# Expert pages: the down product in five matmuls, tail additions on TensorE, three additions of a tile on GpSimd

### Which function is being tuned?

```python
scores = softmax(h @ gate_w.T)
topk_w, topk_idx = top_k(scores, 6)
for e in range(16):
    g = h @ w_gate[e].T
    u = h @ w_up[e].T
    out = silu(g) * u @ w_down[e].T
    y = y + cw[:, e:e + 1] * out          # cw: topk_w where e was chosen, else 0
x = x + layernorm(y)
```

### What does the change do?

The low half of the down weights' first chunk stays an array of its own. The second chunk has 48 rows; the host now writes them twice, at partitions 0 and 64, and the kernel puts the low half of the copy at 64 in place of its high half. `hid` is widened to 256 columns and GpSimd copies columns 128:176 to 192:240, so that one matmul over 128 partitions does two passes of the second chunk. The split of the weights is shared out anew between VectorE and GpSimd. In the pages stage three of the additions of a tile's parts move from VectorE to GpSimd. In the tail VectorE adds three parts to three, and TensorE adds the three sums in PSUM by matmuls with the identity.

```diff
-        wdn = [sb(f"wdn{z}", [P, E, 2, D], F32R) for z in "hl"]
+        wdn = sb("wdn", [P, E, 2, D], F32R)
+        wdn_lo = sb("wdn_lo", [P, E, D], F32R)
...
-        hid = sb("hid", [P, 2, F])
+        hid = sb("hid", [P, 2, 2 * P])
...
         @block.gpsimd (for each slot t, in this order)
                 if 0 <= t + 4 < E:
                     e = t + 4
                     pool.wait_ge(dn_hi, e + 1)
-                    pool.tensor_tensor(wdn[1][:, e], raw_dn[e % 3], wdn[0][:, e].bitcast(F32), ALU.subtract).then_inc(dn_lo, 1)
+                    pool.tensor_tensor(wdn_lo[:, e], raw_dn[e % 3][:, 0], wdn[:, e, 0].bitcast(F32), ALU.subtract).then_inc(dn_lo, 1)
+                    pool.wait_ge(gu_hi, e + 1)
+                    pool.tensor_tensor(wgu[1][:, e, 1], raw_gu[e % 3][:, 1], wgu[0][:, e, 1].bitcast(F32), ALU.subtract).then_inc(gu_last, 1)
+                if in_use(t, 1):
+                    n = t + 1
+                    pool.wait_ge(h_ok, n + 2)
+                    pool.tensor_copy(hid[:, n % 2, P + HALF:P + HALF + F - P], hid[:, n % 2, P:F]).then_inc(h_twice, 1)
                 if in_use(t, -1):
                     n = t - 1
                     pool.wait_ge(y_ok, n + 1)
...
+                for c, q in tiles_at(t):
+                    if 0 <= q < 3:
+                        if q == 0:
+                            pool.wait_ge(y6_in[c % 2], (c // 2 + 1) * DMA)
+                        k = y6[:, c % 2, q]
+                        pool.tensor_tensor(k, k, y6[:, c % 2, 3 + q], ALU.add).then_inc(added, 1)
...
         @block.vector
-                if gap == 1 and 0 <= q < 3:
-                    if q == 0:
-                        dve.wait_ge(y6_in[c % 2], (c // 2 + 1) * DMA)
-                    k = y6[:, c % 2, q]
-                    dve.tensor_tensor(k, k, y6[:, c % 2, 3 + q], ALU.add).then_inc(added, 1)
...
-                    dve.tensor_tensor(wgu[1][:, e], raw_gu[e % 3], wgu[0][:, e].bitcast(F32), ALU.subtract).then_inc(gu_lo, 1)
+                    dve.tensor_tensor(wgu[1][:, e, 0], raw_gu[e % 3][:, 0], wgu[0][:, e, 0].bitcast(F32), ALU.subtract).then_inc(gu_lo, 1)
+                    dve.wait_ge(dn_hi, e + 1)
+                    dve.tensor_tensor(wdn[HALF:, e, 1], raw_dn[e % 3][HALF:, 1], wdn[HALF:, e, 1].bitcast(F32), ALU.subtract).then_inc(dn_last, 1)
...
-            def tail_sum(h, j):
...
+            def tail_add(c):
+                a = late[c // 4][:, c % 4]
                 dve.wait_ge(late_in[c], DMA)
                 half = a[:, 0:3].rearrange("p k d -> p (k d)")
+                dve.tensor_tensor(half, half, a[:, 3:6].rearrange("p k d -> p (k d)"), ALU.add).then_inc(t_add, 1)
+            def tail_stats(c):
+                dve.wait_ge(t_ps, c + 1)
+                if c > 1:
+                    dve.wait_ge(t_step, c // 2 * 2 - 1)
+                dve.bn_stats(c_stats[:, c % 2], tail_bank(c)).then_inc(t_stat, 1)
...
         @block.tensor
-                    for c in range(2):
-                        rows = min(P, F - c * P)
-                        last = pe.transpose(ps_h[0:rows, c], hid[:, t % 2, c * P:c * P + rows], ident[:])
-                    last.then_inc(h_t, 1)
+                    pe.transpose(ps_h[:, 0], hid[:, t % 2, 0:P], ident[:])
+                    pe.wait_ge(h_twice, t + 1)
+                    pe.transpose(ps_h[:, 1], hid[:, t % 2, P:], ident[:]).then_inc(h_t, 1)
...
-                    for p, (a, z) in enumerate(PASSES):
-                        for c in range(2):
-                            last = pe.matmul(ps_y[:, n % 2], hT[a][:, n % 2, c], wdn[z][:, bass.ds(e_down, 1), c].rearrange("p e d -> p (e d)"),
-                                             start=(p == 0 and c == 0), stop=(p == 2 and c == 1))
-                    last.then_inc(y_ps, 1)
+                    pe.matmul(ps_y[:, n % 2], hT[0][:, n % 2, 0], w0, start=True, stop=False)
+                    pe.matmul(ps_y[:, n % 2], hT[0][:, n % 2, 1], w1, start=False, stop=False)
+                    pe.matmul(ps_y[:, n % 2], hT[0][:, n % 2, 0], w0_lo, start=False, stop=False)
+                    pe.matmul(ps_y[:, n % 2], hT[1][:, n % 2, 0], w0, start=False, stop=False)
+                    pe.matmul(ps_y[:, n % 2], hT[1][0:HALF, n % 2, 1], w1_hi, start=False, stop=True).then_inc(y_ps, 1)
...
+            for c in range(8):
+                pe.wait_ge(t_add, c + 1)
...
+                for k in range(3):
+                    last = pe.matmul(tail_bank(c), ident[:], late[c // 4][:, c % 4, k], start=(k == 0), stop=(k == 2))
+                last.then_inc(t_ps, 1)
```

More of the change, by code:

```diff
@@ L1238, in experts @@
         wgu = [sb(f"wgu{z}", [P, E, C, F2], F32R) for z in "hl"]
-        wdn = [sb(f"wdn{z}", [P, E, 2, D], F32R) for z in "hl"]
+        wdn = sb("wdn", [P, E, 2, D], F32R)
+        wdn_lo = sb("wdn_lo", [P, E, D], F32R)
         RAW = C * F2 + 2 * D
+        HALF = P // 2
         raw = [shared[:, j * RAW:(j + 1) * RAW] for j in range(3)]
@@ L1289, in experts @@
         h_ok = sem("h_ok")
+        h_twice = sem("h_twice")
+        dn_last = sem("dn_last")
+        gu_last = sem("gu_last")
         h_t = sem("h_t")
@@ L1301, in experts @@
         c_apply = sem("c_apply")
-        t_sum = sem("t_sum")
+        t_add = sem("t_add")
+        t_ps = sem("t_ps")
+        t_stat = sem("t_stat")
         t_step = sem("t_step")
@@ L1349, in pairs_at, with tail_bank @@
             return [(g, t - first) for g, first in enumerate(PAIR) if 12 <= t - first < 24]
+        def tail_bank(c):
+            return (ps_gu, ps_m)[c // 2 % 2][:, c % 2, 0:D]
         def in_use(t, ahead):
@@ L1363, in weight_load @@
                     sp.wait_ge(gu_lo, e - 2)
-                    sp.wait_ge(dn_lo, e - 2)
+                    sp.wait_ge(dn_last, e - 2)
+                    sp.wait_ge(gu_last, e - 2)
                 sp.dma_start(raw[e % 3], both_d[e]).then_inc(w_in[e % 3], DMA)
@@ L1491, in _ @@
                     n = t + 2
+                    if n == 0:
+                        act.wait_ge(h_ok, 1)
                     act.wait_ge(gu_ps, n + 1)
-                    act.activation(hid[:, n % 2], ps_gu[:, n % 2, 0:F], ACT.Silu).then_inc(silu_ok, 1)
+                    act.activation(hid[:, n % 2, 0:F], ps_gu[:, n % 2, 0:F], ACT.Silu).then_inc(silu_ok, 1)
                 if in_use(t, -1):
@@ L1521, in _ @@
                 for j in range(2):
-                    a = late[h // 2][:, h % 2 * 2 + j, 0]
-                    act.activation(a, a, ACT.Identity, bias=c_bias[:, j:j + 1], scale=c_rstd[:, j:j + 1]).then_inc(t_apply, 1)
+                    act.activation(late[h // 2][:, h % 2 * 2 + j, 0], tail_bank(2 * h + j), ACT.Identity, bias=c_bias[:, j:j + 1], scale=c_rstd[:, j:j + 1]).then_inc(t_apply, 1)
         @block.vector
@@ L1527, in _ @@
             dve.sem_inc(m_out, 2)
-            dve.memset(bank_h[:], 0.0).then_inc(h_ok, 1)
+            dve.memset(hid[:], 0.0).then_inc(h_ok, 1)
             dve.wait_ge(zeroed, 1)
@@ L1604, in _ @@
                     dve.wait_ge(w_in[e % 3], (e // 3 + 1) * DMA)
-                    dve.tensor_copy(wdn[0][:, e], raw_dn[e % 3]).then_inc(dn_hi, 1)
+                    dve.tensor_copy(wdn[:, e], raw_dn[e % 3]).then_inc(dn_hi, 1)
                     dve.wait_ge(gu_hi, e + 1)
-                    dve.tensor_tensor(wgu[1][:, e], raw_gu[e % 3], wgu[0][:, e].bitcast(F32), ALU.subtract).then_inc(gu_lo, 1)
+                    dve.tensor_tensor(wgu[1][:, e, 0], raw_gu[e % 3][:, 0], wgu[0][:, e, 0].bitcast(F32), ALU.subtract).then_inc(gu_lo, 1)
+                    dve.wait_ge(dn_hi, e + 1)
+                    dve.tensor_tensor(wdn[HALF:, e, 1], raw_dn[e % 3][HALF:, 1], wdn[HALF:, e, 1].bitcast(F32), ALU.subtract).then_inc(dn_last, 1)
                 gap(t, 3)
@@ L1611, in _ @@
                     dve.wait_ge(silu_ok, n + 1)
-                    a = hid[:, n % 2]
+                    a = hid[:, n % 2, 0:F]
                     dve.tensor_tensor(a, ps_gu[:, n % 2, F:F2], a, ALU.mult).then_inc(h_ok, 1)
@@ L1627, in _, with tail_mean @@
                     dve.tensor_scalar(words, words, 0, E - 1, ALU.max, ALU.min).then_inc(owner_ok, 1)
-            def tail_sum(h, j):
-                c = 2 * h + j
-                a = late[h // 2][:, h % 2 * 2 + j]
+            def tail_add(c):
+                a = late[c // 4][:, c % 4]
                 dve.wait_ge(late_in[c], DMA)
                 half = a[:, 0:3].rearrange("p k d -> p (k d)")
[L1635 to L1641, removed]
+                dve.tensor_tensor(half, half, a[:, 3:6].rearrange("p k d -> p (k d)"), ALU.add).then_inc(t_add, 1)
[4 more added lines that the diff above has]
+                dve.bn_stats(c_stats[:, c % 2], tail_bank(c)).then_inc(t_stat, 1)
+            def tail_mean(h):
+                dve.wait_ge(t_stat, 2 * h + 2)
+                if h:
+                    dve.wait_ge(t_step, 2 * h)
+                else:
+                    dve.wait_ge(c_apply, 24)
+                for j in range(2):
```

(38 more changed lines are left out.)

### Where does the old version spend its time?

The page is one execution under the profiler, slowest core; times in us unless marked ns, Lnnn a source line. Parts: engine busy times, 40 slices in busy tenths (PEclk is TensorE's granted clock), DMA queues, the critical chain, the costliest instruction groups (busy, mean ns, idle before and its releaser), DMA issues. The chain is left out here.

```text
span 2578.9 us, 49993 instructions
## 1 busy us (share of the span) xinstructions
PE 2418.3 (94%) x16944; PEld 2246.0 (87%) x16944; DVE 1800.7 (70%) x5081; ACT 1487.7 (58%) x3693; POOL 1137.7 (44%) x1414
## 2 busy tenths in 40 slices
PE   6999999999999999999999999999997899999993
PEld 6999999889898988888898889888987899889993
DVE  5776767776777777777777767767776755666665
ACT  3555555565555555565655555556554666666663
POOL 3333333335353534344444444343534655566443
PEclk9999999999999999999999999999999999999997
DMA  3422303022120202120111121111102755777765
GB/s 99 143 75 83 128 22 133 19 81 67 34 70 28 72 24 81 60 72 30 66 49 59 36 89 65 36 63 33 58 21 96 231 167 159 220 209 216 195 188 155
DMA packets 161781, 240.59 MB, mean 93 GB/s; under 512 B 48240, under 2 KB 122496, under 8 KB 161024
## 3 DMA queue, kind: packets, MB, share of 16 engines
q1 hardware_dynamic: 137184, 178.34, 22.5%
q0 software_dynamic: 24352, 59.05, 7.1%
HBM read 144.74 MB, written 96.07 MB: 93 GB/s over the span
## 5 line engine op out<-in xcount | busy, mean ns | idle before, releaser
L780 POOL TENSOR_SCALAR prob<-prob,rtotal 128x1024 f32<-128x1024 f32 (+7 forms) x512 | 384.8, 752 | 1091.8 <-DVE rtotal L979 1089.6
L1028 DVE TENSOR_TENSOR pTl<-ps_t,pTh 128x512 fp32r<-128x512 f32 (+3 forms) x768 | 410.4, 553 | 142.1 <-ACT pTh L905 139.4
L851 ACT ACTIVATE prob<-ps_s,least 128x1024 f32<-128x1024 f32 (+7 forms) x512 | 378.3, 739 | 144.7 <-DVE least L974 143.7
L905 ACT ACTIVATE pTh<-ps_t 128x512 fp32r<-128x512 f32 (+3 forms) x768 | 348.7, 490 | 79.4 <-PE ps_t L1169 79.2
L974 DVE CUSTOM_DVE_ANT_0 ps_s<-ps_s,mask 128x1024 f32<-128x1024 f32 (+7 forms) x512 | 387.1, 756 | 8.3 <-PE ps_s L1120 8.0
L1169 PE MATMUL ps_t<-ident,prob 128*128 128x128 f32 x2304 | 345.5, 276 | 33.3 <-DVE lg L249 13.8
L1132 PE MATMUL ps_w<-pTh,vh 128*128 128x256 f32 (+1 forms) x1280 | 354.7, 277 | 14.0 <-DVE pTl L1028 10.8
L1132 PE MATMUL ps_w<-pTh,vl 128*128 128x256 f32 (+1 forms) x1280 | 360.2, 281 | 0.0
L1132 PE MATMUL ps_w<-pTl,vh 128*128 128x256 f32 (+1 forms) x1280 | 358.5, 280 | 0.0
L1169 PEld LDWEIGHTS ps_t<-ident,prob 128*128 128x128 f32 x2304 | 261.8, 141 | 70.3 <-POOL prob L780 27.5
L1442 POOL DMA_INDIRECT parts<-acc,tags x224 | 221.5, 989 | 209.9 <-ACT acc L1501 182.9
(11 more groups left out here) (212 smaller groups left out, 6015.3 us busy)
## 6 DMA issues: line engine op xcount, KB each, us to landing
sorted<-in_blank SPq DMA_DIRECT2D x8, 3626.0 KB, 14.2
copies<-res SPq DMA_DIRECT2D x32, 768.0 KB
shared<-parts SPq DMA_DIRECT2D x24, 768.0 KB
shared<-in_wqk SPq DMA_DIRECT2D x64, 256.0 KB, 3.5
xs<-sorted SPq DMA_DIRECT2D x112, 128.0 KB
acc<-sorted SPq DMA_DIRECT2D x112, 128.0 KB
shared<-in_both SPq DMA_DIRECT2D x16, 608.0 KB, 5.1
shared<-in_wv SPq DMA_DIRECT2D x32, 256.0 KB, 3.9
```

Of the source, the lines that this page charges most:

```text
L780: pool.tensor_scalar(e, e, rtotal[:, r % 4:r % 4 + 1], 1.0, ALU.mult, ALU.mult).then_inc(prob_ok, 1)
L851: act.activation(probs(r, nb * n).rearrange("p (b n) -> p b n", b=nb), ps_s[:, r % 2, 0:nb, 0:n], ACT.Exp, bias=least[:, r % 4:r % 4 + 1], ...
L905: act.activation(turned(0, s, 4 * n, nb)[:, :, half * P:(half + 1) * P], src, ACT.Copy).then_inc(tr_hi, 1)
L1028: dve.tensor_tensor(lo, src, hi.bitcast(F32), ALU.subtract).then_inc(tr_lo, 1)
```

### How long did it take before?

| what | value |
|---|---|
| measured, median of 3 (lowest, highest) | 2580.25 us (2578.08, 2583.59) |
| profiled execution, own time / span | 2580.72 us / 2578.9 us |
| TensorE busy, share of the span | 2418.3 us, 94% |
| VectorE / ScalarE / GpSimd busy | 1800.7 / 1487.7 / 1137.7 us |
| 2400 to 2500 us: TensorE / VectorE / ScalarE / GpSimd busy | 97.94 / 64.53 / 64.01 / 49.26 us |
| 2540 to 2580 us (tail): TensorE / VectorE busy, moved | 0.15 / 18.50 us, 199 GB/s |

### What happened to the run time?

The kernel now needs 4.8% more time.

The changed kernel takes 2702.47 us (median of 4; 2702.21 to 2705.63) against 2580.42 us before: a ratio of 1.0475, 95% interval 1.0457 to 1.0493, 122 us slower. The profiled execution has a span of 2700.8 us, against 2578.9 us.

The account below looks back on a forecast made before the run. The prediction took TensorE to set the pace in the pages stage, with its transposes now waiting for GpSimd's copy. It summed 2580 + 29 + 24 + 7 - 10 = 2630 us, range 2570 to 2675.

Parts of the forecast that it names:

- the weights stage: Slots in which the weights are loaded and split; the new split there was put near zero.
- The sixth matmul: Down products on TensorE, pages stage: dropping one saves about 0.115 us a page, 26 us over 224 pages if nothing takes over.
- A plain page stays near 2.1 us: Pages stage: the transpose waits on every page for GpSimd's copy behind a scatter, so the 26 us are mostly gone.
- The split of the weights: Sharing the weights split anew between VectorE and GpSimd was put near zero.
- Additions 29 us: Three GpSimd additions of about 0.7 us in six pages, over 144 pages, delay the copy about 0.2 us a page.
- scatters 24: The pages stage's 48 routing scatters on GpSimd, ahead of the copy, cost perhaps 0.5 us each: 24 us.
- transfers 7: Twelve output transfers in the pages stage add about 7 us.
- Some 10 us of gain: Pages where GpSimd is free: half a page's gain from the dropped matmul survives, some 10 us in all.
- The tail: End of the kernel, with its new additions: change put near zero.
- The strongest way to the other side: GpSimd's copy runs ahead in most pages thanks to TensorE's own waits; 26 us come off, 2554 us; faster given 0.17.

### Why was the prediction right in direction and wrong in size?

The forecast was 2630 us (2570 to 2675); measured were 2702.47. The main cause of the 122 us is the copy of 48 columns put into GpSimd's in-order stream, on which the second transpose of every page depends: made by VectorE instead, as a second multiplication, with nothing else touched, the kernel takes 2625.5 us, 77 us less. The second cause is the fifth down matmul's 64 rows: that edit alone makes the kernel before 54 us slower (2633.0 us), and with full rows as well as the moved copy 36 us more come back (2589.3). The third is the additions on GpSimd: put back on VectorE too, another 20 us come back, to 2569.2 us, which is 0.5% faster than before. The shares depend on the order: full rows alone, the copy still on GpSimd, give 33.7 us, and the additions alone give 27.

The prediction named the copy and the additions. It gave no price to the 64 rows and put the weights stage near zero: with full rows alone the kernel takes 2668.8 us, which lies inside the forecast range.

- The sixth matmul was priced at about 0.115 us and a page without it at 1.985 us: this step failed. It priced the new fifth matmul like its neighbours. With all 128 rows and the copy moved, a plain page does take 1.99 us; with 64 rows it takes 2.34. The 64-row weight load is not brought forward under the matmul ahead of it, nor is the next 128-row load, so the matmul starts 0.21 us after its forerunner and the transpose 0.31 us after it, where equal rows follow at 0.115 us. The Trainium skill, page "TensorE: Matmul & The Clock Gate", section "Step-by-step: what each phase is for", says that weight loads are pulled ahead when row groups don't conflict or the load goes to the background weight buffer; among loads of 128 rows the trace agrees (each starts about 0.1 us ahead of its matmul), between 64 and 128 rows no pull-ahead is seen.
- "A plain page stays near 2.1 us", because the copy comes late on every page: the path (scatter, copy, transpose) was right, its reach was not. At 2.34 us a page TensorE is so slow that in plain pages the copy is there in time. With full rows the wait appears (90.2 us in all), and a page near 2131 us, whose second transpose starts 0.06 us behind the copy's end, takes 2.14 us; but the wait is recorded 94 times in the 224 pages there, not on each.
- The split of the weights was put near zero: this failed by 18.7 us, the delay at the sixteenth page. There the copy stands behind two subtractions of 0.92 and 1.10 us that wait for VectorE's cast, which stands behind the eviction of the very transposes that wait for the copy: a loop of 4.18 us a page. Moving the copy alone leaves 1.3 us of this delay.
- Additions 29 us, scatters 24, transfers 7, together 60 us of waiting in the pages: the waits for the copy behind the weights stage add up to 45.6 us. With the additions back on VectorE in the changed kernel they are 27.4, so the additions' part is 18 us and not 29. That this edit gives back 27 us in all, near the 29, is partly luck, since 9 of the 27 are not in this wait. A part of the additions' cost the prediction did not have: they hold VectorE up. With full rows and the copy moved, VectorE's own addition behind them takes 586 ns in place of 417 and waits 9.9 us for GpSimd's sums between 2200 and 2500 us.
- Some 10 us of gain were to survive where GpSimd is free: none did with 64 rows, as the plain page is longer than before. The tail gained 3.0 us where zero was forecast.

Of the 121.9 us between the two profiled spans, 18.7 lie ahead of the sixteenth page and -3.0 in the tail; that leaves 106 us in 208 pages. 208 x 0.24 us of the longer plain page are 50. TensorE's recorded waits there are 59.9 us against 24.0 before, 36 more: 45.6 for the copy are new, while those for VectorE fall. Of the 20 us then left, a part may be the clock: with more waits (71 against 38) TensorE's granted clock averages 0.97 of its upper level (2.4 GHz) over these 599 us, against 0.99 over the 492 before, an estimated 13 us by these rounded shares (0.03 x 599 less 0.01 x 492). That share was not tested by a run, and the rest is not assigned to a step.

The strongest way to the other side, that GpSimd's copy runs ahead and 26 us come off, did not happen in any run with the copy on GpSimd.

### What carries over to other kernels?

Before a matmul is saved by packing, look at the rows of its weight load: one load of another height in a stream of equal ones made a plain page 0.34 us longer here, three times the 0.115 us of the matmul that was saved, and at full height the same matmul stood 0.12 us from its neighbours. A small operation that the bottleneck engine waits for should not be put into the stream of an engine that also runs long scatters and waits of its own; follow the chain once around to see whether it closes a loop. Moving additions off a busy engine need not free it: here VectorE's own next addition took 586 ns in place of 417 beside GpSimd's, waited for GpSimd's sums on top, and with the additions back on VectorE the kernel was 20 us faster.

### What did the runs show of the hardware?

- A weight load of 64 rows is no longer than one of 128 (0.18 against 0.19 us), but with one 64-row load in a stream of 128-row loads a plain page takes 2.44 us in place of 2.10: the two changes of height cost about 0.34 us together. The Trainium skill's table in "Why this matters for your kernels" of "TensorE: Matmul & The Clock Gate" says of small matmuls that one with K=32 takes the same time as one with K=128. Here 64 rows in a stream of 128 are dearer, and the measurement decides: 54 us over 224 pages.
- A VectorE operation with both inputs in SBUF that meets a GpSimd addition takes longer: one that started 0.03 us into an addition of 0.74 took 0.94 us in place of 0.35 and ended 0.23 us after it, while one with an input in PSUM kept its 0.42. The Trainium skill, "SBUF — State Buffer", section "SBUF: two separate sides", tells of an exclusive lock of the shared ports in just these cases; by that rule this operation would take an estimated 0.71 + 0.35 = 1.06 us; the trace agrees roughly, with 0.94.
